# Windowed 7x7 attention: centring moved from a product of its own into the projection weights and the residual

**Profiler page.** How to read it: one execution, slowest core, us unless ns; L and a number is a source line. 1 busy time by engine, 2 the same in 40 slices (tenths; PEclk the granted TensorE clock), 3 DMA queues, 4 the chain that set the end, 5 groups by cost and what they waited for, 6 DMA issues and landing times. The chain is left out here.

```text
span 4967.2 us, 119647 instructions
## 1 busy us (share of the span) xinstructions
PE 4657.7 (94%) x45598; PEld 3042.2 (61%) x45598; DVE 4104.5 (83%) x6648; ACT 3936.1 (79%) x6776; POOL 1214.1 (24%) x870
## 2 busy tenths in 40 slices
PE   2899999997999999999999999999999999999953
PEld 1677777764666666666666666666666666666632
DVE  5788888884888888888888888888888888888833
ACT  0677777775888888888888888888888888888844
POOL 0455555551111111211211121121111112112100
PEclk7899999998999999999999999999999999999977
DMA  6566666652122122222212222221221222122168
GB/s 235 133 160 164 167 161 160 161 135 62 44 52 57 47 49 58 52 48 53 59 46 50 57 50 47 58 56 47 53 57 46 50 57 53 47 56 59 33 264 366
DMA packets 479376, 448.06 MB, mean 90 GB/s; under 512 B 280672, under 2 KB 398944, under 8 KB 476128
## 3 DMA queue, kind: packets, MB, share of 16 engines
q1 hardware_dynamic: 461408, 386.40, 30.0%
q10 hardware_dynamic: 16400, 28.38, 1.5%
q0 software_dynamic: 1008, 25.69, 1.2%
HBM read 156.83 MB, written 77.87 MB: 47 GB/s over the span
## 5 line engine op out<-in xcount | busy, mean ns | idle before, releaser
L1117 DVE CUSTOM_DVE_ANT_0 g_score<-g_s_ps,gbias 128x1024 f32<-128x1024 f32 x1568 | 1914.9, 1221 | 473.3 <-PE g_s_ps L989 445.0
L1073 ACT ACTIVATE g_probs<-g_score,row_min 128x1024 f32<-128x1024 f32 x1568 | 1802.9, 1150 | 385.8 <-DVE row_min L1117 366.7
L973 PEld LDWEIGHTS g_t_ps<-ident,g_probs 128*128 128x128 f32 x12544 | 1449.9, 141 | 392.9 <-issue 64.9
L973 PE MATMUL g_t_ps<-ident,g_probs 128*128 128x128 f32 x12544 | 1649.5, 274 | 20.9 <-DVE g_probs_t L1127 13.7
L1127 DVE COPY g_probs_t<-g_t_ps 128x512 f32<-128x512 f32 x1568 | 1075.8, 686 | 2.8 <-PE g_t_ps L973 2.8
L1064 ACT ACTIVATE g_probs_t<-g_t_ps 128x512 f32<-128x512 f32 x1568 | 926.0, 591 | 118.0 <-PE g_t_ps L973 113.9
L989 PE MATMUL g_s_ps<-g_kstack,g_qstack 128*128 128x512 f16 x3136 | 942.4, 382 | 13.9 <-DMA g_qstack<-g_ql 13.3
L1016 PE MATMUL g_o_ps<-g_probs_t,g_vals 128*32 128x256 f32 x12544 | 839.2, 385 | 0.9 <-DVE g_probs_t L1127 0.9
L989 PEld LDWEIGHTS g_s_ps<-g_kstack,g_qstack 128*128 128x128 f16 x3136 | 243.2, 98 | 668.3 <-issue 372.5
L1180 POOL TENSOR_SCALAR fin<-g_y,out_b_g 128x512 f32<-128x512 f32 x98 | 153.4, 1566 | 1934.4 <-issue 1632.1
L1016 PEld LDWEIGHTS g_o_ps<-g_probs_t,g_vals 128*32 128x32 f32 x12544 | 327.5, 109 | 268.4 <-issue 132.6
(11 more groups left out here) (136 smaller groups left out, 5653.0 us busy)
## 6 DMA issues: line engine op xcount, KB each, us to landing
stack<-parts SPq DMA_DIRECT2D x1024, 98.0 KB, 2.7
chunk<-in_x SPq DMA_DIRECT2D x49, 512.0 KB, 8.3
strip<-in_x SPq DMA_DIRECT2D x32, 784.0 KB, 7.5
net<-done_strip SPq DMA_DIRECT2D x32, 784.0 KB, 4.4
tokens<-net SPq DMA_DIRECT2D x196, 128.0 KB, 3.0
g_kstack<-g_kh SPq DMA_DIRECT2D x392, 64.0 KB, 2.0
g_kstack<-g_kl SPq DMA_DIRECT2D x392, 64.0 KB, 2.0
g_qstack<-g_qh SPq DMA_DIRECT2D x392, 64.0 KB, 2.0
```

The source lines that it names most:

```text
L973: mm = t.transpose(t_ps[:, k, m * P:(m + 1) * P], probs[:, b, at:at + P], c["ident"][:, :])
L1073: a.activation(probs[:, b, :], score[:, b, :], ACT.Exp, bias=row_min[:, b:b + 1], scale=-1.0, accum_out=row_sum[:, p, s:s + 1]).then_inc(e ...
L1117: v_.tensor_tensor_reduce(score[:, b, :], s_ps[:, b, :], c["gbias"][:, h, at:at + GW, :].rearrange("p r c -> p (r c)"), 1.0, 3.0e38, ALU.a ...
```

**Timings so far.**

- median of 3 executions: 4972.52 us (4971.27 to 4973.85)
- profiled execution, its time: 4968.78 us
- its span: 4967.2 us

**Task.**

```python
def tblock(x, ...):                      # x: windows x tokens x 128 channels
    net = mha(x, qkv_w, proj_w, proj_b, rel_table, rel_idx) + x
    net = layernorm(net, ln_g, ln_b)     # over the 128 channels
    shortcut = net
    net = net @ fc1_w.T + fc1_b
    net = net @ fc2_w.T + fc2_b
    return net + shortcut

# image 1 x 128 x 224 x 224, float32, 4 heads of 32 channels
net = group_norm(x)                      # 32 groups
net = tblock(7x7 windows of net)         # 1024 windows of 49 tokens ("block")
net = tblock(32x32 windows of net)       # 49 windows of 1024 tokens ("grid")
out = x + net
```

**Change tried.** The projection weights lose their mean over output channels, and the projection bias is multiplied by the centring matrix; this is done once, in setup, for both attentions. In the block stage the residual is centred too: four products give the mean over channels of each of the strip's four parts on 32 partitions each, ScalarE copies them out, SyncE writes one row of 1568 means to DRAM and reads it back to all partitions, and GpSimd subtracts it from the normalised strip. `z` is then centred when it is made, so `cz` goes, ScalarE squares `z` from SBUF, and the variance product moves to where `cz` stood. The grid stage's code keeps its centring product.

```diff
-BLOCK_TURNS = [("v", 0, UPS, 0), ("o", 0, -3, 1), ("cz", 0, -4, 2), ("t", 0, -2, 0), ("t", 1, -2, 3),
-               ("k", 0, UPS, 1), ("var", 0, -4, 2), ("pj", 0, -3, 0), ("q", 0, UPS, 3), ("y", 0, -4, 2)]
+BLOCK_TURNS = [("v", 0, UPS, 0), ("o", 0, -3, 1), ("var", 0, -4, 2), ("t", 0, -2, 0), ("t", 1, -2, 3),
+               ("k", 0, UPS, 1), ("pj", 0, -3, 0), ("q", 0, UPS, 3), ("y", 0, -4, 2)]
...
 # setup, TensorE and VectorE, for both attentions
+                t.matmul(ps[:, 2 + n, P:P + 1], center[:, :], c["proj_b"][p][:, :], start=True, stop=True)
...
+                link(v.tensor_copy(c["proj_b"][p][:, :], ps[:, 2 + n, P:P + 1]))
+                link(v.tensor_reduce(proj_sum[p][:, :], c["proj_t"][p][:, :], AX_X, ALU.add))
+                link(v.tensor_scalar(proj_sum[p][:, :], proj_sum[p][:, :], -1.0 / P, None, ALU.mult))
+                link(v.tensor_scalar(c["proj_t"][p][:, :], c["proj_t"][p][:, :], proj_sum[p][:, 0:1], None, ALU.add))
...
 # block stage, SyncE, unit i of a strip, ahead of the stack copies (which come at i == 1 and i == 3)
+                    if there(s + 1, NSTRIP) and i == 2:
+                        sp.wait_ge(taken["mn"], s + 2)
+                        if positive(s + 1):
+                            sp.wait_ge(mean_in, 16 * (s + 1))
+                        sp.dma_start(strip_row[0, :].rearrange("(a t) -> a t", a=P // SQUARE),
+                                     mean_s[0:P:SQUARE, :]).then_inc(mean_out, 16)
+                        sp.wait_ge(mean_out, 16 * (s + 2))
+                        if positive(s):
+                            sp.wait_ge(taken["pj"], s * UPS)
+                        sp.dma_start(res[:, 1 - p, :], bass.AP(strip_row.tensor, 0, [[0, P], [1, STRIP]])
+                                     ).then_inc(mean_in, 16)
...
 # TensorE: ahead of the transposes; after the key product; and ahead of the last product
-                        t.wait_ge(taken["pj"], u - 3)
-                        enter("cz", u)
-                        t.matmul(m_ps[:, bank["cz"], 0:UT], c["center"][:, :], z[:, b, :],
-                                 start=True, stop=True).then_inc(made["cz"], 1)
+                        t.wait_ge(sq_made, u - 3)
+                        enter("var", u)
+                        t.matmul(m_ps[:, bank["var"], 0:UT], c["mean_w"][:, :], sq[:, :],
+                                 start=True, stop=True).then_inc(made["var"], 1)
...
-                    if there(u - 4, NU):
-                        t.wait_ge(taken["cz"], u - 3)
-                        enter("var", u)
-                        t.matmul(m_ps[:, bank["var"], 0:UT], c["mean_w"][:, :], sq[:, :],
-                                 start=True, stop=True).then_inc(made["var"], 1)
+                    if i == 0 and there(s + 1, NSTRIP):
+                        if there(u - 4, NU):
+                            t.wait_ge(taken["var"], u - 3)
+                        if positive(s + 1):
+                            t.wait_ge(taken["mn"], s + 1)
+                        for a in range(P // SQUARE):
+                            mm = t.matmul(m_ps[SQUARE * a:SQUARE * (a + 1), bank["var"], 0:UT],
+                                          c["mean_w"][:, 0:SQUARE], xn[:, 1 - p, a * UT:(a + 1) * UT],
+                                          start=True, stop=True)
+                        mm.then_inc(made["mn"], 1)
...
+                        if i == 0 and there(s + 1, NSTRIP):
+                            t.wait_ge(taken["mn"], s + 2)
...
 # ScalarE: the square first in a unit (it stood after the attention copy), then the values; the logarithm
 # stands ahead of the copies of the transposes (it stood after the key copy), where the square was
+                        a.activation(sq[:, :], z[:, b, :], ACT.Square).then_inc(sq_made, 1)
...
-                        a.activation(sq[:, :], m_ps[:, bank["cz"], 0:UT], ACT.Square).then_inc(taken["cz"], 1)
+                        a.wait_ge(made["var"], u - 3)
+                        a.activation(lnv[:, :], m_ps[:, bank["var"], 0:UT], ACT.Ln,
+                                     bias=c["eps"][:, 0:1]).then_inc(taken["var"], 1)
...
+                    if i == 0 and there(s + 1, NSTRIP):
+                        a.wait_ge(made["mn"], s + 2)
+                        if positive(s + 1):
+                            a.wait_ge(mean_out, 16 * (s + 1))
+                        a.activation(mean_s[:, :], m_ps[:, bank["var"], 0:UT], ACT.Copy).then_inc(taken["mn"], 1)
...
 # VectorE
-                        v.tensor_tensor(z[:, 1 - b, :], m_ps[:, bank["pj"], 0:UT],
-                                        res[:, pr, q * UT:(q + 1) * UT], ALU.add).then_inc(taken["pj"], 1)
+                        v.nop(nofuse=True)
+                        v.scalar_tensor_tensor(z[:, 1 - b, :], m_ps[:, bank["pj"], 0:UT], c["proj_b"]["b"][:, 0:1],
+                                               res[:, pr, q * UT:(q + 1) * UT], ALU.add, ALU.add
+                                               ).then_inc(taken["pj"], 1)
...
 # GpSimd
-                    if i == 3 and there(s + 1, NSTRIP):
-                        g.wait_ge(normed, s + 2)
-                        if positive(s):
-                            g.wait_ge(taken["pj"], s * UPS)
-                        g.nop(nofuse=True)
-                        g.tensor_scalar(res[:, 1 - p, :], xn[:, 1 - p, 0:STRIP], c["proj_b"]["b"][:, 0:1], None,
-                                        ALU.add).then_inc(res_made, 1)
+                    if i == 0 and there(s, NSTRIP):
+                        g.wait_ge(mean_in, 16 * (s + 1))
+                        g.tensor_tensor(res[:, p, :], xn[:, p, 0:STRIP], res[:, p, :], ALU.subtract).then_inc(res_made, 1)
```

More of the change, by code:

```diff
@@ L91, in spread @@
     return bass.AP(ap.tensor, ap.offset, dims)
-KINDS = ("w", "var", "y", "k", "q", "r", "pj", "cz", "v", "o", "t")
+KINDS = ("w", "mn", "var", "y", "k", "q", "r", "pj", "cz", "v", "o", "t")
 GRID_TURNS = [("var", 0, -1, 0), ("y", 0, -1, 0), ("k", 0, 1, 0), ("pj", 1, -1, 0), ("k", 1, 1, 0),
@@ L129, in tenant_before, with build @@
             return None
-def build(nc, x, w, out, net1, net2, inverses):
+def build(nc, x, w, out, net1, net2, inverses, strip_row):
     x_flat = x.rearrange("a c h w -> (a c) (h w)")
@@ L160, in build @@
         with ExitStack() as own:
-            block_stage(nc, own, x_flat, net_flat, kept)
+            block_stage(nc, own, x_flat, net_flat, strip_row, kept)
         with ExitStack() as own:
@@ L181, in setup_stage @@
     small = sb("small", [P, 8])
+    proj_sum = {p: sb(f"proj_sum_{p}", [P, 1]) for p in "bg"}
     gbias_in = sb("gbias_in", [GW, NH, GREL, GW])
@@ L392 @@
 FLIPS_B = [PAD * par + BW * i for par in range(2) for i in range(BW)]
-D_STATS = 1 + 2 * 3 + 2 * 2 + 1
+D_STATS = 1 + 2 * 3 + 2 * 6 + 1
 D_GROUPVAR = D_STATS + 4
@@ L408, with block_stage @@
 RESTACK = 16 * NH * 4
-def block_stage(nc, own, x_flat, net_flat, c):
+def block_stage(nc, own, x_flat, net_flat, strip_row, c):
     def sb(name, shape, dt=F32):
@@ L437, in block_stage @@
     z = sb("z", [P, 2, UT])
+    mean_s = sb("mean_s", [P, UT])
     sq = sb("sq", [P, UT])
@@ L461, in block_stage @@
     taken = {k: sem(f"b_took_{k}") for k in KINDS}
-    lnv_made = sem("b_lnv_made")
+    sq_made = sem("b_sq_made")
+    mean_out, mean_in = sem("b_mean_out"), sem("b_mean_in")
     rstd_made = sem("b_rstd_made")
@@ L626, in body @@
                     b = i % 2
+                    if there(u - 4, NU):
+                        a.wait_ge(taken["pj"], u - 3)
+                        if positive(u - 4):
+                            a.wait_ge(made["var"], u - 4)
+                        a.activation(sq[:, :], z[:, b, :], ACT.Square).then_inc(sq_made, 1)
                     if there(s + 1, NSTRIP):
@@ L638, in body @@
                     if there(u - 4, NU):
-                        a.wait_ge(made["cz"], u - 3)
-                        if positive(u - 4):
-                            a.wait_ge(made["var"], u - 4)
-                        a.activation(sq[:, :], m_ps[:, bank["cz"], 0:UT], ACT.Square).then_inc(taken["cz"], 1)
+                        a.wait_ge(made["var"], u - 3)
+                        a.activation(lnv[:, :], m_ps[:, bank["var"], 0:UT], ACT.Ln,
+                                     bias=c["eps"][:, 0:1]).then_inc(taken["var"], 1)
                     if there(u - 2, NU):
@@ L1344 @@
     inverses = nc.dram_tensor("inverses", (2, UNITS // 2, P), F32, kind="Internal").ap()
-    build(nc, aps["x"], aps, out, net1, net2, inverses)
+    strip_row = nc.dram_tensor("strip_row", (1, STRIP), F32, kind="Internal").ap()
+    build(nc, aps["x"], aps, out, net1, net2, inverses, strip_row)
     done = run_bass_kernel_spmd(nc, [{f"in_{name}": arrays[name] for name, _ in _INS}], core_ids=[0])
```

**Estimate beforehand.** TensorE was taken to bound the block stage, SyncE's DMA queue next: a strip of 30.2 us would end near 29.1 us, saving 1.1 us times 32 strips, 35 us less a few for edges, giving 4943 us, range 4915 to 4985.

**After the run.** New time over old: 0.9975, so close to no change.

The changed kernel takes 4959.27 us (median of 12, 4952.73 to 4964.09) against 4971.25 us of the kernel before (12 runs): a ratio of 0.9975, 95% interval 0.9967 to 0.9984. It is faster by 12 us, about 40% of the 29.5 us that were forecast. The profiled execution has a span of 4957.2 us (4967.2 us before); GpSimd's first instruction of the grid stage comes at 1128.50 us instead of 1140.98 us, so the gain lies in the block stage, which starts 1.4 us later (the first strip is normalised at 131.01 us instead of 129.65 us). Between the fifth and the last strip load there are 29.93 us per strip, before 30.34 us.

What follows compares the result with a forecast made beforehand.

Steps and rivals of the forecast that it cites:

- The step that failed: TensorE's strip in the block stage: 29.5 us without its wait falls to 27.7 us, ending near 29.1 us with waits.
- the mean products: TensorE, block stage: four new products of 32 output columns, overlapping as column tiles, counted at 0.8 us per strip.
- The direction and its source: TensorE, block stage: removing the centring product saves about 0.66 us per unit, 2.6 us per strip of four units.
- the other stages keep their time: Outside the block stage: no change in time; only a few us were taken off the saving for the edges.
- GpSimd's subtraction: GpSimd, block stage: the residual becomes a shorter subtraction, off the path; no size given.
- the wait of 0.66 us: TensorE's wait once per strip for restacked queries and keys before the change, expected to grow by about 1 us.
- the round trip of the means: SyncE, between the halves: row out, wait of about 2.4 us, 784 KB broadcast; about 3.3 us, delaying the second half.
- The other side: Broadcast landing after 7.4 us delays GpSimd, exponential and query copy: about 31 us per strip, 5000 us; chance of slower 0.18.
- VectorE's addition: VectorE, block stage: the final addition keeps its length after the change.

**Why the prediction was right about the direction and wrong about the size.**

**Main cause.** The change does take 0.66 us off each unit of TensorE (8 windows; four units are a strip), but the strip can't follow, because the stack copies, the DMAs in SyncE's queue that restack queries and keys, don't fit into the shorter units. Each half of a strip, two units, has 16 of them; they took 13.6 us from data ready to landed, and TensorE now wanted them after 12.65 us. With 8 of the 16 copies of each half the changed kernel took 4915.2 us instead of 4959.27 us, and TensorE had no gap left; the same reduction brought the kernel before only 10 us (4961.9 us). So the change is worth 47 us when the copies are out of the way and 12 us when they are not: about 35 us are lost to copies that were just short enough before.

**The step that failed.** The prediction took 0.66 us per strip as TensorE's wait for the stack before the change, so it put the strip at 27.7 us of TensorE's own work and 29.1 us with the waits, a gain of 1.1 us per strip. Measured, the strip went from 30.34 to 29.93 us, a gain of 0.41 us. About 0.5 us of the missing 0.69 us are that wait, which was not there: by the starts of its score products TensorE needed 30.16 us before, so all waits together cost 0.2 us. The other 0.2 us are the mean products, 1.0 us per strip and not 0.8. In 32 strips that is 22 us, against 17.5 us by which the whole gain fell short of the 29.5 us forecast. After the change the waits cost 1.4 us per strip (29.93 against the 28.53 us that TensorE needs), just what lies between 27.7 and 29.1 us; that is luck, since the prediction looked for them in the wrong half. By its own words, 0.66 us of wait that grow by about 1 us, its strip would have been 29.4 us.

**The direction and its source: right.** Removing the centring product was to shorten a unit by 0.66 us; the starts of the score products show 7.54 us before and 6.88 us after. That the other stages keep their time held to a few us: in the traces setup is 1.4 us longer, the block stage ends 12.5 us sooner, and the whole span is 10.0 us shorter, so what follows it took 2.5 us more of 3826 us. GpSimd's subtraction is shorter, as expected (3354 ns instead of 4962).

**Where the wait of 0.66 us came from.** It was a row of the weight-load engine (PEld): 13.2 us in 22 waits for the stack, 0.6 us each. The same engine stands idle 0.56 us before a score product that nothing holds up. These two rows are of the kernel before (timeline of the weight loads):

```profile
503.86 0.59 PEld L538 LDWEIGHTS s_ps<-stack 128*64 128x64 f16 x32 [0.56 <-issue]
...
526.57 0.59 PEld L538 LDWEIGHTS s_ps<-stack 128*64 128x64 f16 x32 [0.65 <-DMA stack<-parts]
```

The late copy cost at most the difference, 0.09 us. The matmuls' own row says 0.4 us in 600 us. With the wait of 0.66 us taken off, the prediction began from 29.5 us and came to 27.7 us for TensorE's strip, 0.8 us too low. The Trainium skill, "TensorE: Matmul & The Clock Gate", section "Architectural detail: the array is 16× 32×32, not 1× 128×128", says that TensorE's queue can pull weight loads ahead of running matmuls; the trace before agrees: the loads for the variance product start at 500.80 us, while the key product runs from 500.47 to 501.29 us. What TensorE needs is three units of 6.88 us and one of 7.89 us with the mean products, 28.53 us, and that is the strip with 8 copies (28.55 us).

**What doesn't arrive: the right queue, the wrong item in it.** The prediction put the rest on the round trip of the means between the two halves of the copies, which would delay the second half past the moment its data are ready. It did so by 0.3 us on average and 1.4 us at most, and took 2.1 us of the queue, not 3.3 us, with 1.1 us of waiting for the row instead of 2.4; between 300 and 900 us TensorE waited once for a second half and 18 times for a first half, whose copies stand ahead of the round trip. Without the round trip the kernel took 4948.55 us, so the round trip costs 11 us, much of it in the first strips, and TensorE's wait for the stack stayed (18.9 us in 600 us, 18.1 us with it). The copies themselves are the larger part. In the trace of the changed kernel one first half starts at 496.88 us, when its data are ready, issues until 508.73 us and has landed by 510.48 us: 13.6 us, which is also the mean over the 18 strips that waited. TensorE, two units on, wanted it after 12.65 us. With units of 7.54 us it had 1.3 us more. The 18.1 us in 600 us are 0.9 us of the 1.4 us per strip; the rest is not traced to one wait. The prediction named both numbers, 12 us for a half and about 2.4 us to land, but didn't hold one half against two units of the new length.

**Both halves count.** With 8 of 16 copies in the first half alone the kernel took 4936.74 us, in the second half alone 4941.08 us. Behind the second half stands the load of a coming strip; with a short first half VectorE waited 18.3 us for that load in 600 us (4.6 us with all copies), and TensorE's wait for the stack fell from 18.1 to 2.0 us.

**The other side did not come.** The prediction's way to a slower kernel was a late broadcast that holds up GpSimd and through it ScalarE. GpSimd did wait 29.0 us for it in 600 us, but ScalarE waited only 4.4 us for GpSimd, and without the broadcast TensorE's wait for the stack stayed. VectorE's addition, which was to keep its length, grew from 563 to 617 ns with its third operand; with 8 copies TensorE is busy without a gap all the same.

**What to carry to other kernels.**

When the engine that sets the pace gets faster, hold every chain that was hidden behind it, in us from data ready to data landed, against the new period and not the old one; here 13.6 us of copies met a window that shrank from about 14 to 12.65 us. Count the DMA issues of a queue as time of an engine: the 16 issues of a half took as long with half the bytes. And such a queue need not be full to be the limit: SyncE still waited 54.6 us in 600 us for the data of the copies. Last, read a wait from the row of the matmuls, not of the weight loads, before counting it as time that can be won.

**What the runs showed of the hardware.**

The issue of a stack copy in SyncE's queue takes 0.60 us (median of 646 in the changed kernel; 585 ns at the least, 2.2 us at the most, 0.69 us on average), and sixteen of them 11.7 us on average, with 98 KB each; with 49 KB each they took 11.5 us. The Trainium skill, "DMA: Bandwidth & Descriptors", section "Issuing engines are not separate DMA queues", says that the sequencer's time to start a DMA is usually small beside the DMA itself. For a single copy that holds, with 0.60 us against a landing of 2.8 us in the kernel before; but as the issues follow one another and the landings overlap, 11.7 us of issues are most of the 13.6 us of a half.

Reading one row of 6.1 KB back to 128 partitions (784 KB) landed in 5.4 us, sooner than the load of a strip of the same size, which stands behind a store (8.0 us), so many reads of the same few KB of DRAM were not slow. Four products of 32 output columns, each 507 ns for a pass in the records, delayed the product behind them by 0.8 us in all, where four products of full width one behind the other take 2.6 us by their starts: the four column tiles do overlap.
